# Moving tokens to their experts by scatters instead of gathers in a two-layer mixture-of-experts kernel

**Profiler page.** How to read it: one execution, slowest core, us unless ns; L and a number is a source line. 1 busy time by engine, 2 the same in 40 slices (tenths; PEclk the granted TensorE clock), 3 DMA queues, 4 the chain that set the end, 5 groups by cost and what they waited for, 6 DMA issues and landing times. The chain is left out here.

```text
span 1412.6 us, 33398 instructions
## 1 busy us (share of the span) xinstructions
PE 1160.2 (82%) x9398; PEld 872.8 (62%) x9399; DVE 957.4 (68%) x2795; ACT 600.8 (43%) x1399; POOL 727.6 (52%) x947
## 2 busy tenths in 40 slices
PE   1589999999999877998999678888873289999870
PEld 0467777777777644765666347666653188888540
DVE  3568888888887647745666257888763877777433
ACT  1256676767676541113444124444433015555310
POOL 5567778787877430023553476553121026555476
PEclk9999999999999988999999699999986559999995
DMA  9545565656565416001334110111000003336225
GB/s 204 138 114 144 138 150 136 151 140 148 139 147 125 107 45 248 0 16 41 79 85 67 42 30 16 35 34 38 17 16 15 16 13 73 76 77 74 57 53 160
DMA packets 120672, 120.28 MB, mean 85 GB/s; under 512 B 21024, under 2 KB 108544, under 8 KB 115616
## 3 DMA queue, kind: packets, MB, share of 16 engines
q1 hardware_dynamic: 109024, 99.31, 27.7%
q0 software_dynamic: 9536, 19.90, 7.8%
q10 hardware_dynamic: 2048, 0.27, 0.1%
HBM read 72.37 MB, written 40.76 MB: 80 GB/s over the span
## 5 line engine op out<-in xcount | busy, mean ns | idle before, releaser
L715 DVE TENSOR_REDUCE neg_max<-s 128x2 f32<-128x512 f32 (+1 forms) x384 | 245.9, 678 | 11.0 <-PE s L287 10.8
L504 ACT ACTIVATE probs<-st 128x512 f32<-128x512 f32 x384 | 215.5, 596 | 72.6 <-PE st L310 69.8
L1233 POOL DMA_INDIRECT e_xs<-table,e_at x170 | 161.1, 948 | 130.8 <-issue 58.8
L774 POOL TENSOR_SCALAR_AFFINE_SELECT probs<-probs 128x512 f32<-128x512 f32 x256 | 158.8, 637 | 94.2 <-ACT probs L504 94.0
L287 PE MATMUL s<-Ks,Qs 128*128 128x128 bf16 (+1 forms) x1536 | 155.0, 224 | 41.8 <-DMA Qs<-zeros_bf 39.6
L1291 PE MATMUL e_gb<-e_gu,e_xsT 128*128 x522 | 178.6, 453 | 0.5 <-DVE e_h L1345 0.4
L287 PEld LDWEIGHTS s<-Ks,Qs 128*128 128x128 bf16 (+1 forms) x1536 | 114.2, 100 | 69.7 <-DMA Qs<-zeros_bf 30.0
L310 PE MATMUL st<-Qs,Ks 73*128 73x256 bf16 (+1 forms) x1024 | 150.2, 249 | 6.0 <-DMA Qs<-shiftT 3.4
L1328 ACT ACTIVATE e_gate<-e_gb,e_xs 128x128 f32<-128x128 f32 (+1 forms) x261 | 94.5, 398 | 111.6 <-PE e_gb L1291 111.5
L1339 DVE COPY e_hT<-e_hb 128x256 f32<-128x256 f32 x170 | 72.2, 425 | 82.5 <-PE e_hb L1300 82.2
L948 PE MATMUL e_r<-xT,e_shared_gu 128*128 (+1 forms) x192 | 97.5, 647 | 22.6 <-DVE e_hidden L1115 22.6
(11 more groups left out here) (212 smaller groups left out, 2373.3 us busy)
## 6 DMA issues: line engine op xcount, KB each, us to landing
Ks<-k_parts SPq DMA_DIRECT2D x96, 192.0 KB
Qs<-q_parts SPq DMA_DIRECT2D x96, 192.0 KB
e_sorted_y<-e_ys SPq DMA_DIRECT2D x41, 256.0 KB
k_parts<-parts SPq DMA_DIRECT2D x32, 192.0 KB, 2.1
q_parts<-parts SPq DMA_DIRECT2D x32, 192.0 KB, 2.4
table<-xn SPq DMA_DIRECT2D x32, 132.0 KB, 3.6
table<-xn SPq DMA_DIRECT2D x8, 528.0 KB, 4.0
q_parts<-parts SPq DMA_DIRECT2D x32, 128.0 KB, 2.3
```

The lines of the kernel that those rows point to most:

```text
L504: nc.scalar.activation(probs[g][:, part * 512:(part + 1) * 512], st_bank[i % ST_BANKS][:, :], ACT.Exp, scale=scale).then_inc(exp_done, 1)
L715: nc.vector.tensor_reduce(by_tile[:, t, h1:h1 + nh], s_bank[i % S_BANKS][:, 0:nh * (t + 1) * P].rearrange("p (h k) -> p h k", h=nh), AX.X, ...
L774: nc.gpsimd.affine_select(out=tile, in_=tile, compare_op=ALU.is_ge, fill=0.0, base=0, pattern=[[0, GH], [1, P]], channel_multiplier=-1).th ...
L1233: nc.gpsimd.indirect_dma_start(out=xs[u][:, :], out_offset=None, in_=m.table, in_offset=bass.IndirectOffsetOnAxis(ap=at[c][:, u:u + 1], ax ...
```

**Timings so far.**

| what | value |
|---|---|
| median of 3 runs | 1408.38 us |
| the profiled execution: time, span | 1414.3 us, 1412.6 us |
| mean granted clock of TensorE | 0.918 |
| busy: PE, DVE, ACT, POOL | 1160.2, 957.4, 600.8, 727.6 us |
| attention | 0 to about 522 us |
| routing and shared expert, layer 0 | to about 646 us |
| experts, layer 0 | to about 783 us |
| convolution | to about 1098 us |
| routing, layer 1 | to about 1157 us |
| experts, layer 1 | to about 1320 us |
| combine and shared expert, layer 1 | to 1412.6 us |
| DMA: bytes, packets | 120.28 MB, 120672 |

**Task.**

```python
x = x + _L0_attn_ref(_layernorm(x), ...)      # causal attention, 16 heads of 8
x = x + _L0_ffn_ref(_layernorm(x), ...)       # 16 experts, hidden 256, top 1, and a shared expert
x = x + _L1_attn_ref(_layernorm(x), ...)      # FFT convolution with a modulation
x = x + _L1_ffn_ref(_layernorm(x), ...)       # 8 experts, hidden 128, top 2, and a shared expert

# L0 ffn: expert_out of a token is down[e] of up * silu(gate), input scaled by sigmoid(logit) of its one expert
shared = silu(x @ w_gate.T) * (x @ w_up.T) @ w_down.T
out = shared + expert_out.sum(axis=0)
# L1 ffn: a token goes to two experts, each with its softmax score
h = silu(xe @ w1[e]) * (xe @ w3[e])
out_routed = out_routed + where(m, h @ w2[e], 0.0)
out = hs @ w2s[0]                             # shared expert
out = out.at[token_idx].add(out_routed)
```

**Patch.** Routing now computes only the slot of each token. For each tile of 128 tokens GpSimd scatters the rows (features, scores, token number; in layer 1 also the token's residual with the shared expert's result, 1040 B a row in all) into a sorted table in HBM. Unused slots hold fill rows, written beforehand (layer 0 at the end of attention, layer 1 during the convolution), whose token number lies outside of the table. The experts phase loads four tiles at a time by direct transfers on SyncE's queue, in two buffers, and GpSimd scatters each result tile to its tokens: in layer 0 to a buffer that the convolution loads directly, in layer 1 straight to the output. The shared expert of layer 1 is computed in the routing phase, and the combine phase is gone. Layer 0's expert weights are loaded by ScalarE's queue in four parts each.

```diff
 # routing, VectorE and TensorE
-            link(nc.vector.tensor_scalar(slot_part[:, 1, :], m.slot_i[:, :], 7, None, ALU.logical_shift_right))
...
-                for u in range(INV):
-                    pe.wait_ge(built, (k - INV0) * INV + u + 1)
-                    nc.tensor.matmul(inv_bank[:, 0:NJ], onehot[u][:, 0:P], onehot[u][:, P:P + NJ],
-                                     start=False, stop=False, skip_group_check=True).then_inc(inverted, 1)
...
         def iteration(k, like):
+            if like == 0:
+                class_sizes()
+                slots()
+            if like < NCHUNK:
                 hide(k, like)
 # the shared expert's result
+            summed = stage[:, bass.ds((k - 1) * TPC, TPC), ROW:m.ROWX] if m.carries else rows
+            nc.vector.tensor_tensor(summed, y_bank[:, :].rearrange("p (t d) -> p t d", t=TPC), rows, ALU.add
                                     ).then_inc(y_added, 1)
 # routing, GpSimd
+        m.pads_wait(pool)
+        if m.carries:
+            pool.wait_ge(stage_in[0], 16 * NCHUNK)
+            nc.gpsimd.tensor_copy(stage[:, :, TOKEN], env.w.token[:, :]).then_inc(named, 1)
+            pool.wait_ge(named, 1)
+        for k in range(NCHUNK):
+            if m.carries:
+                pool.wait_ge(y_added, k + 1)
+                rows = stage[:, k * TPC:(k + 1) * TPC, :]
+            else:
+                pool.wait_ge(stage_in[k % SRING], 16 * (k // SRING) + 16)
...
+            if k == 0:
+                pool.wait_ge(link_step, SLOTS)
+            for t in range(TPC):
+                at = k * TPC + t
+                nc.gpsimd.indirect_dma_start(out=m.sorted_x, out_offset=bass.IndirectOffsetOnAxis(
+                    ap=m.slot_i[:, at:at + 1], axis=0), in_=rows[:, t, :], in_offset=None
+                    ).then_inc(rows_out[k % LANES], 16)
 # routing, ScalarE
+        first.memory_free(act)
+        for load in weights:
+            load(act)
 # experts, GpSimd
-            nc.gpsimd.indirect_dma_start(out=xs[u][:, :], out_offset=None, in_=m.table,
-                                         in_offset=bass.IndirectOffsetOnAxis(ap=at[c][:, u:u + 1], axis=0)
-                                         ).then_inc(gathered[u], 16)
...
+                pool.wait_ge(y_copied, t + 1)
+                nc.gpsimd.indirect_dma_start(out=m.y_rows, out_offset=bass.IndirectOffsetOnAxis(
+                    ap=at[g % IRING][:, t % GROUP:t % GROUP + 1], axis=0), in_=ys[t % XRING][:, :],
+                    in_offset=None, bounds_check=NT * P - 1, oob_is_err=False).then_inc(y_out[g % 2], 16)
 # experts, SyncE
+        m.rows_scattered(sp)
+        for g in range(GROUPS):
+            if g >= 2:
+                sp.wait_ge(h_done, picks * GROUP * (g - 1))
+                sp.wait_ge(at_ready, g - 1)
+            sp.dma_start(xs[g % 2][:, 0:tiles, :], rows(g)[:, :, 0:ROW]).then_inc(xs_in[g % 2], 16)
+            if m.carries:
+                if g >= 2:
+                    sp.wait_ge(y_copied, GROUP * (g - 1))
+                sp.dma_start(xf[g % 2][:, 0:tiles, :], rows(g)[:, :, ROW:m.ROWX]).then_inc(xf_in[g % 2], 16)
 # fill rows
+def fill_pads(sp, m, first, tiles):
+    rows = m.sorted_x[bass.ds(first * P, tiles * P), :].rearrange("(t p) d -> p t d", p=P)
+    sp.dma_start(rows, m.pad[:, 0:m.ROWX].unsqueeze(1).broadcast_to([P, tiles, m.ROWX])).then_inc(m.pads_in, 16)
 # convolution
-                for t in range(GT):
-                    nc.gpsimd.indirect_dma_start(out=yg[:, t, :], out_offset=None, in_=m0.sorted_y,
...
+                sp.dma_start(yg[:, :, :], m0.y_rows[bass.ds((q + A) * GTOK, GTOK), :].rearrange(
+                    "(t p) d -> p t d", p=P)).then_inc(gathered, 16)
+            if on(i, c, B):
+                fill_pads(sp, m1, (q + B) * pads if isinstance(i, int) else (i + (c + B)) * pads, pads)
-def combine_phase(nc, ctx, env, m):
...
 # SyncE at the end of attention
-            load(experts0_loads, experts0_in)
-            load(conv_loads, conv_in)
-            load(layer1_loads, layer1_in)
+            fill_pads(sp, m0, 0, m0.NJ)
...
+            route0[0](sp, [lambda sp: load(conv_loads, conv_in), lambda sp: load(layer1_loads, layer1_in)])
```

More of the change, by code:

```diff
@@ L851, with row_buffers, route_and_shared_phase @@
 TPC = CHUNK // P
-INV0 = 4
-INV = 8
 XRING = 8
[L855 to L864, removed]
+GROUP = 4
+IRING = 4
+SRING = 4
+TOKEN = D + 2
+def row_buffers(ctx, env, m):
+    m.xs = [env.sb(ctx, m.name + f"xs{i}", [P, GROUP, ROW], F32) for i in range(2)]
+    m.xf = [env.sb(ctx, m.name + f"xf{i}", [P, GROUP, D], F32) for i in range(2)] if m.carries else None
+    m.at = [env.sb(ctx, m.name + f"at{i}", [P, GROUP], I32) for i in range(IRING)]
+def route_and_shared_phase(nc, ctx, env, m, first):
     sb, ps, sem = env.sb, env.ps, env.sem
@@ L872, in route_and_shared_phase @@
     KT, NJ, CL, RT, RB = m.KT, m.NJ, m.CL, m.RT, m.RB
-    RING = INV
     COLS = RT * CL
[L876 to L890, removed]
@@ L891, in route_and_shared_phase @@
-    if shared:
+    TOTALS_FIRST = RB > 2
+    HEAD = 4
+    keep = sb(ctx, m.name + "keep", [P, CL, NT], F32)
+    ranks = keep.rearrange("p e t -> p (e t)").rearrange("p (t e) -> p t e", e=CL)
+    totals = sb(ctx, m.name + "totals", [P, CL, NT], F32)
+    upto = sb(ctx, m.name + "upto", [P, CL, NT], F32)
+    counts = sb(ctx, m.name + "counts", [P, 5, CL], F32)
+    counts_i = sb(ctx, m.name + "counts_i", [P, 2, CL], I32)
+    slot = sb(ctx, m.name + "slot", [P, NT], F32)
+    past = sb(ctx, m.name + "past", [P, CL], F32)
@@ L892, in route_and_shared_phase @@
+    tile_down = sb(ctx, m.name + "tile_down", [P, m.picks], F32)
+    tile_class = sb(ctx, m.name + "tile_class", [P, 6], F32)
+    if m.carries:
+        spare = env.logits0.rearrange("p t e -> p (t e)").rearrange("p (w f c) -> p w f c", w=2, c=CHUNK)
+        gate_s, hidden = spare[:, 0], spare[:, 1]
+    else:
         gate_s = sb(ctx, m.name + "gate_s", [P, KT, CHUNK], F32)
         hidden = sb(ctx, m.name + "hidden", [P, KT, CHUNK], F32)
-    bank = [ps(ctx, m.name + f"r{int(shared)}{i}", [P, 512], F32) for i in range(8)]
+    if m.carries:
+        stage = sb(ctx, m.name + "stage", [P, NT, m.ROWX], F32)
+    else:
+        stage = sb(ctx, m.name + "stage", [P, SRING, TPC, m.ROWX], F32)
@@ L896, in route_and_shared_phase @@
+    bank = [ps(ctx, m.name + f"r{i}", [P, 512], F32) for i in range(8)]
     gu_bank = bank[0:2 * KT]
-    y_bank, inv_bank = bank[2 * KT], bank[2 * KT + 1]
+    y_bank = bank[2 * KT]
     rank_bank = bank[8 - RB:8]
[L899 to L930, removed]
+    total_bank = bank[0:RB] if TOTALS_FIRST else bank[2 * KT:2 * KT + RB]
@@ new lines, in route_and_shared_phase, with rows_scattered @@
+    y_added = sem(ctx, m.name + "sy_added")
+    LANES = 1 if m.carries else SRING
+    stage_in = [sem(ctx, m.name + f"stage_in{i}") for i in range(LANES)]
+    named = sem(ctx, m.name + "rows_named")
+    rows_out = [sem(ctx, m.name + f"rows_out{i}") for i in range(LANES)]
+    m.shared_added = lambda eng: eng.wait_ge(y_added, NCHUNK)
+    def rows_scattered(eng):
+        for r in range(LANES):
+            eng.wait_ge(rows_out[r], 16 * TPC * NCHUNK // LANES)
+    m.rows_scattered = rows_scattered
@@ L931, in chunks @@
+    def chunks(eng, body, between=None):
+        for k in range(HEAD):
             body(k, k)
@@ L933, in chunks @@
             between()
[L934 to L940, removed]
+        with eng.Fori(0, NCHUNK - HEAD) as i:
+            body(i + HEAD, HEAD)
+        body(NCHUNK, NCHUNK)
     def tensor_program(pe):
@@ L976, in iteration @@
         def iteration(k, like):
-            if shared and 0 < like < NCHUNK:
+            if 0 < like < NCHUNK:
                 gate_and_up(k, like)
-            if route and like == 3:
+            if like == 3:
                 pe.wait_ge(link_step, EXPERTS)
@@ L985, in iteration, with scalar_program @@
                 last.then_inc(experts_filled, 1)
-            if shared and like > 0:
-                if route and like == 1:
+            if like > 0:
+                if like == 1:
                     pe.wait_ge(totals_copied, RB)
                 down(k, like)
[L990 to L994, removed]
-                for u in range(INV):
-                    pe.wait_ge(built, (k - INV0) * INV + u + 1)
-                    nc.tensor.matmul(inv_bank[:, 0:NJ], onehot[u][:, 0:P], onehot[u][:, P:P + NJ],
-                                     start=False, stop=False, skip_group_check=True).then_inc(inverted, 1)
-        if shared:
-            m.weights_wait(pe)
+        m.weights_wait(pe)
+        if TOTALS_FIRST:
+            sort_inputs()
+            pe.wait_ge(totals_copied, RB)
             gate_and_up(0, 0)
-        if route:
+        else:
+            gate_and_up(0, 0)
             sort_inputs()
[L1004 to L1010, removed]
+        chunks(pe, iteration)
+        pe.wait_ge(y_added, NCHUNK)
+    def scalar_program(act, weights=()):
         nc.scalar.preload_act_table(ACT.Silu)
```

(104 more changed lines are left out.)

193 lines of the change are left out of this document (88 added, 105 removed).

**Predicted.** TensorE was taken to set the pace in the experts' loops, with changes only outside them: 1408 - 30 (layer 1) + 5 (layer 0) - 14 (convolution) = 1369 us. Predicted 1370 us, range 1345 to 1402 us.

**Effect.** Change in run time: -1.5%.

| | before | after |
|---|---|---|
| median | 1410.54 us (4 runs, 1408.16 to 1416.88) | 1390.03 us (4 runs, 1389.06 to 1393.07) |
| ratio, 95% interval | | 0.985 (0.981 to 0.989) |
| profiled execution: time, span | 1414.3, 1412.6 us | 1390.52, 1388.8 us |
| mean granted clock | 0.918 | 0.923 |
| busy: PE, DVE, ACT, POOL | 1160.2, 957.4, 600.8, 727.6 us | 1122.3, 889.9, 598.6, 737.5 us |

The account below looks back on a forecast made before the run.

Parts of the forecast that it names:

- the new loop: Layer 1 before its experts: 64 scatters at a gather's price, 1.25 us apart, 80 us; 60 us added at layer 1's start.
- slow case: 128 scatters ahead of the experts at 1.97 us each add 130 us, to about 1500 us; chance of ending slower 0.09.
- what is left behind the last tile: End of layer 1: final gathers go, results are scattered as they come, some 5 us left; 88 us removed.
- the experts' loop keeps its pace: Experts' loops: pace unchanged if a four-tile load lands within four tiles (7 us).
- the clock that did not come: Layer 1's experts: TensorE's clock, already at full, gives back 2 of the 60 us added.
- Layer 0's routing: Layer 0, attention to first tile: scatters from about 560 to 645 us after fill rows and weights; +5 us, up to +25.
- Convolution: Convolution: one direct load of 4 us replaces eight gathers in three places where VectorE waited 23.6 us; about -14 us.
- the start of layer 1: Layer 1's routing: inversion goes, 64 scatters come; first sorted load about 1220 us against 1157 us, 60 us added.

**Why the prediction was right in direction and range, and half off in size.**

The forecast was 1370 us with a range of 1345 to 1402 us; the median was 1390.03 us, inside the range, with 20.5 us gained where 38 us were forecast.

**The main cause of the gain.** In layer 1, 92.5 us behind the last down projection (64 gathers one behind the other on GpSimd, with the shared expert beside them) became 12.8 us: -79.7 us. In their place 64 scatters came in ahead of the experts, at GpSimd's pace of 1.26 us each: +57.6 us, of which 31.6 us with TensorE wholly idle. With half of these scatters left out, the stretch from layer 1's slots to its experts' first transpose fell from 95.3 to 72.0 us and the kernel to 0.970 of before (the whole change: 0.985). So layer 1's gain is a swap of one serial GpSimd loop for another, and what is left is mostly the inversion (27 us of one-hot matmuls) and the shared expert, which now runs under the scatters. Layer 0 and the convolution together gave 0.5 us.

The forecast of the new loop, 60 us added, was right to 3 us: a scatter of 1040 B rows costs GpSimd what a gather of 512 B rows did (0.96 against 0.94 us). Within it two small errors cancelled in part: the first scatter came 7.8 us behind the finished slots where 5 us were forecast, as GpSimd waited for the shared expert's first result, and landing with the first sorted load took about 5 us where 12 us were. The forecast's slow case, a scatter of 1.97 us, did not occur: the longest of 128 took 1.22 us.

**The failed step: what is left behind the last tile.** The forecast said that "some 5 us" are left behind the last tile. It was 12.8 us, 8 us more. The last scatter did end 5.0 us behind the start of the last down projection (1381.0 against 1376.0 us), and SyncE saw every row landed at 1382.2 us. What the forecast put at nothing is GpSimd's drain, an instruction at the end of its program: it ended 7.5 us behind the last scatter, and the program with it. With the last five scatters left out (their tiles held fill rows only) the tail fell to 5.7 us. The kernel before had such a drain too, 5.9 us behind its last gather, but there it ended at 1412.0 us beside the output's last store (1412.2 us) and cost nothing of its own.

**The failed step: the experts' loop keeps its pace.** The forecast took 2 us off, as TensorE's clock would stand at its full level when layer 1's experts begin, and set as condition for the rest that a four-tile load lands within four tiles (7 us). The stretch from first transpose to last down projection rose from 161.4 to 167.7 us instead.

The clock gave nothing back. It was granted at 1.00 while TensorE worked on the shared expert, but the scatters outlast that work by 26 us, TensorE stood idle, and the clock was 0.50 from 1180 to 1200 us, as it was before the change from 1100 to 1160 us. The first 9 to 10 us of layer 1's experts ran at 0.78, against 0.73 before, and TensorE's busy time in the whole stretch was 160.2 us against 159.2.

The load did land in 3.2 us, but it had only 3.5 us. The timeline of the changed kernel (SPq is SyncE's issue):

```profile
1281.58 0.37 SPq L1367 DMA_DIRECT2D e_xf<-e_sorted_x  x1
...
1282.04 0.46 SPq L1363 DMA_DIRECT2D e_xs<-e_sorted_x  x1
...
1285.58 0.27 PE L1274 MATMUL e_xb<-ident,e_xs 128*128 128x128 f32 x1
...
1286.77 0.61 PE L1301 MATMUL e_yb<-e_down,e_hT 128*128 x4
...
1288.09 0.32 PE L1274 MATMUL e_xb<-ident,e_xs 128*128 128x128 f32 x1 [0.71 <-issue]
```

```profile
L1259 PEldq TENSOR_LOAD <-e_down_at x1: 1169/1169/1169, 1286.7 to 1286.7; - x1
```

The features (L1363) are issued behind the residual (L1367), which waits for result copies that VectorE makes more than a tile behind TensorE. They land just in time for the transpose at 1285.6 us. TensorE itself loses nothing there, but its sequencer, held by this wait, no longer runs ahead; one tile later it starts the load of the experts' offsets (1.17 us) only at 1286.7 us, TensorE finishes its queued matmuls at 1287.4 us and idles 0.7 us. This happens once in eight tiles (11 waits, 7.2 us): the idle time of TensorE in the stretch rose from 2.2 to 7.5 us. With the features issued ahead of the residual, both still loaded, the stretch was 160.2 us, with 1.3 us idle; with the residual loaded for the first two groups of tiles only, it was the same. In layer 0, whose groups have one transfer, the loop kept its pace (124.0 us before, 124.1 us after, from first to last down projection). So the cause of the longer stretch is the order of the two transfers on SyncE's queue, and not their traffic.

**Layer 0's routing.** For the new routing of layer 0 the forecast was +5 us, up to +25; measured +9.0 us (9 to 12 us over five kernels with the same layer 0). The mechanism was as forecast: the scatters wait for fill rows. 5.3 MB of fill rows and 6.3 MB of weights together take 38.0 us (35 forecast), the slots have been ready for 22 us by then (537.7 against 559.4 us), and the scatters end at 643.8 us. A limit that the forecast did not name stands beside them: the shared expert's last addition ends at 643.2 us. With the weights held back until the fill rows had landed, these took 23.9 us, but layer 0's routing took 132.5 us instead of 124.8, as ScalarE's part of the shared expert was held back too. That the fill rows took 38.0 us beside the weights and 23.9 us without them agrees with the Trainium skill, DMA: Bandwidth & Descriptors, section "Issuing engines are not separate DMA queues": transfers issued by different engines run on the same 16 DMA engines and interleave. That the forecast's times of day were met (first scatter at 559.4 us for 560, first transpose at 648.0 us for 651) is luck: attention happened to end 7.5 us earlier in this execution.

**Convolution.** The forecast was -14 us, from 23.6 us of waits on gathers in three places and a direct load of 4 us in place of each (which makes 11.6 us, not 14); measured -9.5 us from the first transpose of layer 0 to the slots of layer 1. These waits are gone, the loads landing in 4.2 to 5.8 us well ahead of their use. Between the first and the last of the eight additions of layer 0's results the gain was 16.3 us (179.3 to 163.0 us), less than 23.6 us: VectorE's waits for TensorE at the modulation, for one, grew from 5.7 to 14.1 us. The first addition came 5.2 us later behind the last down projection (20.5 against 15.3 us), and the experts themselves took 1.6 us more (their first 13.5 us at a granted clock of 0.84, against 1.00 before). Results are now scattered by GpSimd, the last one at 784.4 us, and only then the convolution may load: VectorE's wait for them is 5.7 us, where the wait for the stored results was 2.2 us. That is 3.5 of the 5.2 us; where the rest comes from was not tested. The convolution's part depends on layer 1's: with layer 0 left as before and layer 1 changed, this stretch was 482.6 us, 8.1 us longer than before. It then held the gathers and the fill rows of layer 1 together; that the two disturb each other was not tested.

**Sum.** The forecast's terms add up to -39 us; measured were -16.3 us behind attention in the profiles, and -20.5 us in the medians of the whole kernel. The 22.7 us between forecast and profile are 8.3 in the tail, 8.3 in layer 1's experts (6.3 longer, and 2 of the clock that did not come), 4.5 in the convolution, 4.0 in layer 0's routing, less 2.4 at the start of layer 1.

**What to carry to other kernels.**

Moving indirect transfers from behind a stage to ahead of it does not remove them: count them at GpSimd's pace on the new side first, and ask what can run beside them there. A transfer that is issued in order behind another with a later wait inherits that wait; put the one that is needed first ahead, even if both wait nearly as long. And a load that lands just in time can still cost, one tile later, the run-ahead that hid something else, so look at the sequencer's own loads and not only at the engine's waits. Where indirect transfers become a program's last work, count GpSimd's drain behind them.

**What the runs showed of the hardware.**

- GpSimd's drain at the end of the program ended 7.5 us behind the end of its last indirect scatter in six kernels, 7.1 us in the one without the last five scatters, and 5.9 us behind the last gather in the kernel before. In the changed kernel SyncE had seen these rows landed 6 us earlier.
- An indirect scatter cost GpSimd 0.96 us with 1040 B rows and also with 528 B rows, and 0.98 us with 512 B rows and a check of bounds. The gathers took 0.94 us.
- The load of the experts' offsets by TensorE's sequencer (TENSOR_LOAD) took 0.6 to 1.35 us in layer 1, with a median of 1.1 us. In the kernel before it cost TensorE 0.1 us or nothing, where matmuls for 1.2 us or more were still queued as it began; in the changed kernel it showed as 0.5 to 0.8 us of idle time in every second load, and in the one shown above they lasted 0.7 us.
- In the changed kernel TensorE's clock was granted at 0.95 to 1.00 from 1120 to 1180 us, while it worked on the shared expert, and at 0.50 from 1180 to 1200 us, when it had nothing to do.
- The same attention program ended between 523.2 and 530.7 us in eight executions, a spread larger than most single effects here. Stretches between marks were steadier: layer 0's routing as before took 115.8 and 115.6 us in two different kernels, and as changed 124.8 to 127.4 us in five.
